# Products of k and v written into the state buffer in SBUF and scanned there in place, with v broadcast a whole step at a time

## The chip, the cores and the metric

The kernel runs on 1 core of one Trainium2 chip. The metric is the device time of one launch in microseconds (us). Engines: PE is TensorE (PEld its weight loads), DVE is VectorE, ACT is ScalarE, POOL is GpSimd, SP issues the DMAs.

## The reference

Input x is 16 sequences of 256 tokens with 512 channels. A first block does self-attention, cross-attention and an MLP. A second block, the one that matters here, is an RWKV-style layer with 32 heads of 16 channels. For every head it keeps a 16x16 state:

```python
x = ref_attention_and_mlp(...)          # stages A and B of the kernel
# second block (stage C)
xa = ln(x); sx = shifted(xa) - xa
xw, xk, xv, xr, xg = xa + sx * (maa_j + mix_j)       # five token mixes
w = exp(-exp(time_decay + tanh(xw @ decay_w1) @ decay_w2))
r, k, v, g = xr @ Wr.T, xk @ Wk.T, xv @ Wv.T, silu(xg @ Wg.T)
def step(s, inp):
    k_l, v_l, w_l, r_l = inp
    a = k_l[..., :, None] * v_l[..., None, :]        # outer product, per head
    out = einsum('bhs,bhst->bht', r_l, faaaa * a + s)
    return a + w_l[..., None] * s, out
y = groupnorm(outs) * g @ Wo.T + x
y = y + sigmoid(xr2 @ fWr.T) * (square(relu(xk2 @ fWk.T)) @ fWv.T)
```

## The kernel before, in words

The program is four blocks in a row: self-attention, cross-attention, the MLP (`phase_b`, ends at about 2410 us) and `phase_c`, the second block. The change is in `phase_c` alone. All data is float32. Channels lie on the 128 partitions in KC = 4 chunks, tokens (T = 256) run along the free dimension, so a tensor of one sequence is 128 x 4 x 256.

`phase_c` walks over the 16 sequences in iterations. Iteration k runs three parts side by side, each for another sequence: "wkv" is the recurrence of sequence k, "back" finishes sequence k-1 (group norm, Wo, the channel mix), "front" prepares sequence k+1 (mixes, w, k, r, v, g), and "norm" begins sequence k+2. An iteration has RS = 16 steps n, one for each value column n of a head. In step n:

- PE broadcasts column n of v over all partitions into the PSUM tensor `vb`, in two matmuls of 512 columns, one per half i (two chunks each), at L1645 (`broadcast_v`). Half 0 stands at the start of PE's step, half 1 in its middle.
- DVE (`recur`, L1468) multiplies a half of `vb` by k in place in PSUM (L1474), then runs two scans of 256 tokens, one per chunk (L1479), s(t+1) = w(t) s(t) + a(t), that read w from SBUF and the product from PSUM and write the states into `S` in SBUF, slot n % 4. It does this for both halves, with other reads between the halves. `scanned` counts halves.
- ACT puts the start state into column 0 of the slot (L1355, `start_state`).
- POOL multiplies the slot by r (L1201) once both halves are scanned.
- PE sums the states of a pair of steps over the channels of a head, three steps behind (L1656, `sum_states`), into the PSUM tensor `acc`.

Everything else of an iteration is spread over the same 16 steps by the table FILLS (L922): for each step, which PSUM units PE fills before and after the middle of the step; `take` goes through the table on PE, ACT and DVE. Each engine works strictly in the order of its program; between engines there are only semaphores. POOL has, besides the multiplication by r, about one further instruction in most steps: the additions of xa to the five mixes (`add_xa`, L1159, steps 0, 1, 4, 5, 7), the group norm (L1164 to L1173, step 2), z times g (L1181, step 3), two additions for the channel mix (L1191), and some more in steps 6, 8, 11, 12, 13, 15. PE waits for most of them: the k projection (L1545, step 3) for the addition of step 1, the transposes of z (L1531, step 4) for the group norm, the product with Wo (L1552, step 5) for z times g.

The order of the four instructions that the change replaces:

```python
nc.vector.tensor_tensor(pair(vb, i), pair(kT[:, par, :, :], i), pair(vb, i), ALU.mult)
nc.vector.drain()
for c in (2 * i, 2 * i + 1):
    op = nc.vector.tensor_tensor_scan(S[:, n % 4, c, 1:T + 1], wT[:, par, c, :], vb[:, c, :],
                                      s0[:, par, c, n:n + 1], ALU.mult, ALU.add)
```

Of the kernel before, what the change touches and what calls it, by code (L numbers as in the profile page):

```python
# [20 lines left out]
ALU = mybir.AluOpType  # L21
# [3 lines left out]
P = 128  # L25
B, T, C = 16, 256, 512
KC = C // P
# [887 lines left out]
def phase_c(nc, d, out, w, dsem):  # L915
# [24 lines left out]
    with ExitStack() as ctx:  # L940
# [21 lines left out]
        s0 = sb("s0", P, 2, KC, RS)  # L962
        S = sb("S", P, 4, KC, T + 1)

# [48 lines left out]
        th_ready, g_used = sem("th_ready"), sem("g_used")  # L1013
        a0_ready, w_ready, vb_filled, scanned = sem("a0_ready"), sem("w_ready"), sem("vb_filled"), sem("scanned")
        z_ready, summed, acc_read = sem("z_ready"), sem("summed"), sem("acc_read")
# [52 lines left out]
        with nc.Block() as block:  # L1068
# [72 lines left out]
            def _(pool):  # L1141
                nc.gpsimd.memset(mix2[:, :, :], 0.0).then_inc(zeros_ready, 1)
                nc.gpsimd.memset(tT[:, :, :], 1.0)
                nc.gpsimd.memset(neghalf[:, :], -0.5)
                nc.gpsimd.memset(gather[:, :], 0.0)
# [50 lines left out]
                def body(k, parts, par):  # L1196
                    for n in range(RS):
                        if "wkv" in parts:
                            pool.wait_ge(a0_ready, step(k, n))
                            pool.wait_ge(scanned, half(k, n, 1))  # L1200
                            nc.gpsimd.tensor_tensor(S[:, n % 4, :, 0:T], S[:, n % 4, :, 0:T], rT[:, par, :, :],  # L1201
                                                    ALU.mult).then_inc(z_ready, 1)
                        if "back" in parts:
                            back(k, n, 1 - par)
                        if "front" in parts and n in (0, 1, 4, 5, 7):
                            add_xa(k, MIX[(0, 1, 4, 5, 7).index(n)])
                        if "norm" in parts:
# [14 lines left out]
            def _(act):  # L1222
# [48 lines left out]
                def move(k, name, par):  # L1271
# [25 lines left out]
                    elif what == "dec2":  # L1297
                        if i == 0 and not before(k, 1):
                            act.wait_ge(scanned, k * 2 * RS)
                        for c in range(2):  # L1300
                            op = nc.scalar.activation(wT[:, other, 2 * i + c, :], channels(name)[:, c, :], ACT.Exp,
                                                      bias=col(w["cols"], "time_decay", 2 * i + c))
                        op.then_inc(done, 1)
                        if i == 1:
                            nc.scalar.drain()
                            nc.scalar.activation(wT[:, other, :, :], wT[:, other, :, :], ACT.Exp, scale=-1.0).then_inc(w_ready, 1)
                    elif what == "k":
# [49 lines left out]
                def body(k, parts, par):  # L1357
                    for n in range(RS):
                        if n > 0:
                            take(k, FILLS[n - 1][1], parts, par)  # L1360
# [16 lines left out]
                        if n == 14 and "norm" in parts:  # L1377
# [4 lines left out]
                            op.then_inc(xxx_scaled, 1)  # L1382
                        if "wkv" in parts:
                            start_state(k, n, par)
                        take(k, FILLS[n][0], parts, par)
# [7 lines left out]
            def _(dve):  # L1393
# [73 lines left out]

                def recur(k, n, i, par):  # L1468

                    if n == 0 and i == 0:  # L1470
                        dve.wait_ge(s0_loaded, 16 * k + 16)
                        dve.wait_ge(w_ready, k + 1)
                    dve.wait_ge(vb_filled, half(k, n, i))
                    nc.vector.tensor_tensor(pair(vb, i), pair(kT[:, par, :, :], i), pair(vb, i), ALU.mult)  # L1474
                    nc.vector.drain()  # L1475
                    if i == 0 and (not first(k) or n >= 4):
                        dve.wait_ge(summed, k * (RS // 2) + ((n - 4) // 2 + 1))
                    for c in (2 * i, 2 * i + 1):
                        op = nc.vector.tensor_tensor_scan(S[:, n % 4, c, 1:T + 1], wT[:, par, c, :], vb[:, c, :],  # L1479
                                                          s0[:, par, c, n:n + 1], ALU.mult, ALU.add)  # L1480
                    op.then_inc(scanned, 1)

                def body(k, parts, par):
                    for n in range(RS):
                        if "wkv" in parts:
                            recur(k, n, 0, par)
                        if n == 1 and "back" in parts:
# [10 lines left out]
                        if "wkv" in parts:  # L1498
                            recur(k, n, 1, par)
                        if n == 2 and "back" in parts:  # L1500
# [12 lines left out]
            def _(pe):  # L1513
# [123 lines left out]
                def broadcast_v(k, n, i, par):  # L1637

                    if n == 0 and i == 0:
                        pe.wait_ge(v_stacked, 32 * k + 32)  # L1640
                        pe.wait_ge(upper_moved, 16 * k + 16)
                    if not first(k) or n > 0:
                        pe.wait_ge(scanned, half(k, n - 1, i))
                    place, slab = n % 2 * 4 + n // 4, (n % 4 // 2 + i) % 2
                    nc.tensor.matmul(pair(vb, i), spread[:, place, :], pair(vhl[:, par, slab, :, :], i),  # L1645
                                     start=True, stop=True).then_inc(vb_filled, 1)

                def sum_states(k, j):
# [4 lines left out]
                    for n in (j, j + 1):  # L1653
                        for i in range(2):
                            tile, o = (n + 2 * i) % 4, n // 4
                            op = nc.tensor.matmul(pair(acc, i)[32 * tile:32 * tile + 32, :, :],  # L1656
                                                  gather[:, 24 - 8 * o:56 - 8 * o], pair(S[:, n % 4, :, 0:T], i),
                                                  start=(o == 0), stop=(o == 3))
                    op.then_inc(summed, 1)

                def body(k, parts, par):
                    for n in range(RS):
                        if "wkv" in parts:
                            broadcast_v(k, n, 0, par)
                        if n % 2 and (n == 1 and "back" in parts or n > 1 and "wkv" in parts):
# [4 lines left out]
                        take(k, FILLS[n][0], parts, par)  # L1670
                        if "wkv" in parts:
                            broadcast_v(k, n, 1, par)
                        take(k, FILLS[n][1], parts, par)
# [82 lines left out]
```

## Time and profile before

| what | us |
|---|---|
| median of 3 runs | 4260.67 (4258.37 to 4265.11) |
| the profiled execution, its own time | 4252.74 |
| its span in the trace | 4250.9 |
| busy in the span: PE, DVE, ACT, POOL | 3730.4, 2998.0, 2057.8, 1742.2 |
| `phase_c`, first POOL multiplication by r to last | 2522.7 to 4173.9 |
| one iteration in the steady stage | 105.6 |
| in it busy: PE, DVE, ACT, POOL (of 106) | 98.5, 84.9, 33.5, 65.3 |

An iteration's length is the distance of two additions at L1489 (3250.15 and 3355.78). The busy times are those of one window of 106 us. The granted TensorE clock is 0.97 to 0.98 of full speed in the steady stage and 0.954 over the span.

### The profile page before, as it was taken

To read this page: it belongs to the slowest core of one execution; us is meant where nothing else is said; L and a number is where in the kernel's file an instruction comes from. 1 tells how busy PE (TensorE), PEld (TensorE's weight loads), DVE (VectorE), ACT (ScalarE), POOL (GpSimd) and SP (SyncE) were. 2 spreads that over 40 slices of the span, in tenths; PEclk is the share of its full clock that TensorE was granted. 3 is DMA by queue.
4 is the path that set the end of the run, shared out by engine and by line. 5 is a ranking of instruction groups with operands and counts; after the bars stand their busy time and mean duration, and the time that the engine had idled before them with its cause. 6 is when DMAs were issued, how large, how long until landed. Compare 5 with 4: busy or idle time off the path is not lost. (4 is left out here: it accounts for less than half of the span.)

```text
span 4250.9 us, 71399 instructions
## 1 busy us (share of the span) xinstructions
PE 3730.4 (88%) x21636; PEld 2882.3 (68%) x21636; DVE 2998.0 (71%) x6732; ACT 2057.8 (48%) x5384; POOL 1742.2 (41%) x1210
## 2 busy tenths in 40 slices
PE   5998998588888886999999778999999999999976
PEld 4777777477777774899999655666666666666643
DVE  5777777477777775556556338888888878888872
ACT  4777777367777675545545322333333333333322
POOL 2444444144444441000000135666666666666652
PEclk9999999799999997999999889999999999999988
DMA  3434434344444443010010210000000000000000
GB/s 110 104 99 109 104 99 104 96 116 118 104 114 110 122 104 116 30 44 30 30 41 33 73 50 18 24 24 23 24 23 24 23 24 23 24 23 23 23 18 15
DMA packets 146611, 256.58 MB, mean 60 GB/s; under 512 B 27184, under 2 KB 32048, under 8 KB 145424
## 3 DMA queue, kind: packets, MB, share of 16 engines
q1 hardware_dynamic: 146448, 254.49, 22.0%
q8 instruction: 92, 1.51, 0.2%
q14 instruction: 71, 0.58, 0.0%
HBM read 107.62 MB, written 33.55 MB: 33 GB/s over the span
## 5 line engine op out<-in xcount | busy, mean ns | idle before, releaser
L1201 POOL TENSOR_TENSOR c_S<-c_S,c_rT 128x1024 f32<-128x1024 f32 x256 | 558.1, 2180 | 458.4 <-DVE c_S L1479 417.6
L1479 DVE TENSOR_TENSOR_SCAN c_S<-c_wT,c_s,c_vb 128x256 f32<-128x256 f32 x1024 | 709.0, 734 | 45.0 <-issue 2.7
L1474 DVE TENSOR_TENSOR c_vb<-c_kT,c_vb 128x512 f32<-128x512 f32 x512 | 352.4, 688 | 286.4 <-PE c_vb L1645 255.6
L348 POOL TENSOR_TENSOR x_prob<-x_prob,x_rsums 128x512 f32<-128x512 f32 x256 | 275.2, 1075 | 477.7 <-DVE x_rsums L510 477.7
L348 POOL TENSOR_TENSOR s_prob<-s_prob,s_rsums 128x512 f32<-128x512 f32 x256 | 275.2, 1075 | 431.0 <-DVE s_rsums L510 431.0
L1645 PE MATMUL c_vb<-c_vhl,c_spread 128*128 128x512 f32 x512 | 300.4, 597 | 73.6 <-DVE c_S L1479 60.6
L404 ACT ACTIVATE x_prob<-x_t,x_tmin 128x256 f32<-128x256 f32 x512 | 256.4, 502 | 218.3 <-DVE x_tmin L503 218.0
L404 ACT ACTIVATE s_prob<-s_t,s_tmin 128x256 f32<-128x256 f32 x512 | 256.5, 502 | 193.9 <-DVE s_tmin L503 193.6
L862 PE MATMUL b_ps<-b_ln_high,b_w_high 128*128 128x256 f32 x1024 | 290.9, 284 | 14.8 <-DVE b_ln_low L804 14.8
L863 PE MATMUL b_ps<-b_ln_low,b_w_high 128*128 128x256 f32 x1024 | 290.8, 284 | 0.0
L864 PE MATMUL b_ps<-b_ln_high,b_w_low 128*128 128x256 f32 x1024 | 290.8, 284 | 0.0
L499 DVE SCALAR_TENSOR_TENSOR x_ps_s<-x_ps_s,x_mask 128x512 f32<-128x512 f32 x256 | 177.8, 695 | 93.7 <-PE x_ps_s L592 72.9
L499 DVE SCALAR_TENSOR_TENSOR s_ps_s<-s_ps_s,s_mask 128x512 f32<-128x512 f32 x256 | 177.6, 694 | 90.3 <-PE s_ps_s L592 62.7
L1159 POOL TENSOR_TENSOR c_xmix<-c_xmix,c_xaT 128x1024 f32<-128x1024 f32 x80 | 174.1, 2176 | 145.8 <-DVE c_xmix L1423 135.1
L602 PE MATMUL x_ps_t<-w_ident,x_prob 128*128 128x128 f32 x1024 | 163.3, 283 | 71.8 <-ACT x_probT L414 62.6
L760 ACT ACTIVATE b_shared<-b_ps,w_cols 128x256 f32<-128x256 f32 x256 | 123.3, 481 | 206.8 <-PE b_ps L864 204.9
L503 DVE CUSTOM_DVE_ANT_0 x_t<-x_ps_s,x_mneg 128x256 f32<-128x256 f32 x512 | 197.1, 422 | 31.0 <-issue 3.3
L503 DVE CUSTOM_DVE_ANT_0 s_t<-s_ps_s,s_mneg 128x256 f32<-128x256 f32 x512 | 197.1, 422 | 29.3
L602 PE MATMUL s_ps_t<-w_ident,s_prob 128*128 128x128 f32 x1024 | 161.8, 281 | 59.7 <-ACT s_probT L414 51.0
L862 PEld LDWEIGHTS b_ps<-b_ln_high,b_w_high 128*128 128x128 f32 x1024 | 197.7, 193 | 15.8 <-ACT b_ln_high L748 15.2
L862 PE MATMUL b_ps<-b_w_high,b_act_high 128*128 128x512 f32 x512 | 201.6, 394 | 5.1 <-DVE b_act_low L825 5.0
L863 PE MATMUL b_ps<-b_w_low,b_act_high 128*128 128x512 f32 x512 | 199.5, 390 | 0.0
(266 smaller groups left out, 10572.4 us busy)
## 6 DMA issues: line engine op xcount, KB each, us to landing
s_stack<-s_parts_qk SPq DMA_DIRECT2D x384, 128.0 KB, 2.4
x_stack<-x_parts_qk SPq DMA_DIRECT2D x384, 128.0 KB, 2.4
s_x_in<-in_x SPq DMA_DIRECT2D x16, 512.0 KB, 3.6
s_xb<-in_x SPq DMA_DIRECT2D x16, 512.0 KB, 4.1
x<-s_x_out SPq DMA_DIRECT2D x16, 512.0 KB, 4.8
x_enc<-in_ctx SPq DMA_DIRECT2D x16, 512.0 KB, 4.4
x_x_in<-x SPq DMA_DIRECT2D x16, 512.0 KB, 3.7
x_xb<-x SPq DMA_DIRECT2D x16, 512.0 KB, 4.1
```

The source lines that it names most:

```text
L348: nc.gpsimd.tensor_tensor(prob[:, h % 4, :, :], prob[:, h % 4, :, :], rsums[:, h, :].unsqueeze(2).to_broadcast([P, TC, T]), ALU.mult).then ...
L404: op = nc.scalar.activation(prob[:, n % 4, tc, :], t[:, n % 2, tc, :], ACT.Exp, bias=tmin[:, n, tc:tc + 1], scale=-1.0, accum_out=psums[:, ...
L499: nc.vector.scalar_tensor_tensor(ps_s[:, n % 2, :, :], ps_s[:, n % 2, :, :], -SCALE, mask[:, :, :], ALU.mult, ALU.mult)
L503: op = nc.vector.tensor_tensor_reduce(out=t[:, n % 2, tc, :], in0=ps_s[:, n % 2, tc, :], in1=mneg[:, tc, :], scale=1.0, scalar=3.0e38, op0 ...
L602: op = nc.tensor.transpose(ps_t[:, h % 2, kc, tc * P:(tc + 1) * P], prob[:, h % 4, tc, kc * P:(kc + 1) * P], w["ident"][:, :])
L862: nc.tensor.matmul(out, sh, mh, start=start, stop=False)
L863: nc.tensor.matmul(out, sh, ml, start=False, stop=False)
L864: return nc.tensor.matmul(out, sl, mh, start=False, stop=stop)
L1201: nc.gpsimd.tensor_tensor(S[:, n % 4, :, 0:T], S[:, n % 4, :, 0:T], rT[:, par, :, :], ALU.mult).then_inc(z_ready, 1)
L1474: nc.vector.tensor_tensor(pair(vb, i), pair(kT[:, par, :, :], i), pair(vb, i), ALU.mult)
L1479: op = nc.vector.tensor_tensor_scan(S[:, n % 4, c, 1:T + 1], wT[:, par, c, :], vb[:, c, :], s0[:, par, c, n:n + 1], ALU.mult, ALU.add)
L1645: nc.tensor.matmul(pair(vb, i), spread[:, place, :], pair(vhl[:, par, slab, :, :], i), start=True, stop=True).then_inc(vb_filled, 1)
```

## The change

1. The product of k and v is now one DVE instruction of 4 x 255 elements per step. It reads k from SBUF and `vb` from PSUM and writes into columns 1 to 255 of the slot of `S` in SBUF. It counts `vb_read`.
2. The scan is one DVE instruction over all 4 x 256 elements, in place in `S`: both of its tensors, w and the products, are now in SBUF. Column 0 of a chunk holds the start state (written by ACT, as before), and column 0 of w is zero, so the carry from the chunk before is dropped. The decays are therefore stored one column to the right (ACT's exponentials write 1:T), and POOL sets column 0 once at the start. The last token's state, which nobody reads, is no longer computed, and `S` loses its 257th column; POOL's multiplication by r now runs over contiguous data.
3. PE's two broadcasts of a step both stand at its start and wait for `vb_read` of the step before, no longer for the scans.
4. The scan waits for ACT's start state, which ACT now writes at the start of its step.

```diff
@@ phase_c, tiles
-        S = sb("S", P, 4, KC, T + 1)
+        S = sb("S", P, 4, KC, T)
@@ pool
+                nc.gpsimd.memset(wT[:, :, :, 0], 0.0)
...
-                            pool.wait_ge(a0_ready, step(k, n))
-                            pool.wait_ge(scanned, half(k, n, 1))
-                            nc.gpsimd.tensor_tensor(S[:, n % 4, :, 0:T], S[:, n % 4, :, 0:T], rT[:, par, :, :],
+                            pool.wait_ge(scanned, step(k, n))
+                            nc.gpsimd.tensor_tensor(S[:, n % 4, :, :], S[:, n % 4, :, :], rT[:, par, :, :],
                                                     ALU.mult).then_inc(z_ready, 1)
@@ scalar
-                            op = nc.scalar.activation(wT[:, other, 2 * i + c, :], channels(name)[:, c, :], ACT.Exp,
+                            op = nc.scalar.activation(wT[:, other, 2 * i + c, 1:T], channels(name)[:, c, 0:T - 1], ACT.Exp,
...
                     for n in range(RS):
+                        if "wkv" in parts:
+                            start_state(k, n, par)
                         if n > 0:
                             take(k, FILLS[n - 1][1], parts, par)
...
-                        if "wkv" in parts:
-                            start_state(k, n, par)
                         take(k, FILLS[n][0], parts, par)
@@ vector
-                def recur(k, n, i, par):
...
-                    dve.wait_ge(vb_filled, half(k, n, i))
-                    nc.vector.tensor_tensor(pair(vb, i), pair(kT[:, par, :, :], i), pair(vb, i), ALU.mult)
+                def products(k, n, par):
...
+                    if not first(k) or n >= 4:
+                        dve.wait_ge(summed, k * (RS // 2) + ((n - 4) // 2 + 1))
+                    dve.wait_ge(vb_filled, half(k, n, 1))
+                    nc.vector.tensor_tensor(S[:, n % 4, :, 1:T], kT[:, par, :, 0:T - 1], vb[:, :, 0:T - 1],
+                                            ALU.mult).then_inc(vb_read, 1)
+
+                def scan(k, n, par):
                     nc.vector.drain()
-                    for c in (2 * i, 2 * i + 1):
-                        op = nc.vector.tensor_tensor_scan(S[:, n % 4, c, 1:T + 1], wT[:, par, c, :], vb[:, c, :],
-                                                          s0[:, par, c, n:n + 1], ALU.mult, ALU.add)
-                    op.then_inc(scanned, 1)
+                    dve.wait_ge(a0_ready, step(k, n))
+                    nc.vector.tensor_tensor_scan(flat(S[:, n % 4, :, :]), flat(wT[:, par, :, :]), flat(S[:, n % 4, :, :]),
+                                                 0.0, ALU.mult, ALU.add).then_inc(scanned, 1)
@@ vector, body
-                            recur(k, n, 0, par)
+                            products(k, n, par)
...
-                            recur(k, n, 1, par)
+                            scan(k, n, par)
@@ tensor
-                        pe.wait_ge(scanned, half(k, n - 1, i))
+                        pe.wait_ge(vb_read, step(k, n - 1))
...
-                            broadcast_v(k, n, 0, par)
+                            for i in range(2):
+                                broadcast_v(k, n, i, par)
...
-                        if "wkv" in parts:
-                            broadcast_v(k, n, 1, par)
```

DVE, steps 1 and 2 of an iteration with all parts, before the change (L1489 adds the bonus to `acc`, L1423 reads a mix unit, the SCALAR_TENSOR_TENSOR rows of c_S are the scans, L1493 is the variance of the group norm):

```order
L1474 TENSOR_TENSOR c_vb<-c_kT,c_vb 128x512
L1479 SCALAR_TENSOR_TENSOR c_S<-c_wT,c_s,c_vb 128x256 x2
L1489 TENSOR_TENSOR c_b<-c_acc,c_bonusT 128x1024
L1421 ISA
L1423 TENSOR_TENSOR c_xmix<-c_ps,c_sx 128x512
L1421 REGISTER_ALU
L1423 TENSOR_TENSOR c_xmix<-c_ps,c_sx 128x512
L1473 REGISTER_ALU
L1474 TENSOR_TENSOR c_vb<-c_kT,c_vb 128x512
L1479 SCALAR_TENSOR_TENSOR c_S<-c_wT,c_s,c_vb 128x256 x2
```

The same place with the change:

```order
L1478 TENSOR_TENSOR c_S<-c_kT,c_vb 128x4x255
L1493 TENSOR_TENSOR c_b<-c_acc,c_bonusT 128x1024
L1424 ISA
L1426 TENSOR_TENSOR c_xmix<-c_ps,c_sx 128x512
L1424 REGISTER_ALU
L1426 TENSOR_TENSOR c_xmix<-c_ps,c_sx 128x512
L1483 REGISTER_ALU
L1484 SCALAR_TENSOR_TENSOR c_S<-c_wT,c_S 128x1024
```

The bonus addition and the two reads of a mix unit now stand behind one product and ahead of the whole scan; before, they stood behind half of both.

PE, the same two steps before the change (L1656 sums states, L1582 fills a mix unit, L1604 fills y):

```order
L1645 MATMUL c_vb<-c_vhl,c_spread 128x512
L1656 MATMUL c_acc<-c_S,c_gather 32x512 x4
L1582 MATMUL c_ps<-c_tT,c_mix 128x256 x2
L1630 REGISTER_ALU
L1582 MATMUL c_ps<-c_tT,c_mix 128x256 x2
L1643 REGISTER_ALU
L1645 MATMUL c_vb<-c_vhl,c_spread 128x512
L1630 REGISTER_ALU
L1604 MATMUL c_ps<-c_centred,c_b 128x128 x4
```

With the change:

```order
L1649 MATMUL c_vb<-c_vhl,c_spread 128x512 x2
L1660 MATMUL c_acc<-c_S,c_gather 32x512 x4
L1586 MATMUL c_ps<-c_tT,c_mix 128x256 x2
L1634 REGISTER_ALU
L1586 MATMUL c_ps<-c_tT,c_mix 128x256 x2
L1634 REGISTER_ALU
L1608 MATMUL c_ps<-c_centred,c_b 128x128 x4
```

The second broadcast of the step moved from PE's middle to its start. POOL's instructions stand in the same order as before.

## Rows read from the trace of the kernel before

**Rows 1.** The page: span, and busy time of each engine.
```profile
span 4250.9 us, 71399 instructions
PE 3730.4 (88%) x21636; PEld 2882.3 (68%) x21636; DVE 2998.0 (71%) x6732; ACT 2057.8 (48%) x5384; POOL 1742.2 (41%) x1210
```
**Rows 2.** Windows: one iteration; steps 10 to 15; steps 0 to 9; around phase_c's start.
```profile
2720.00:2826.00 106.00, 98.52 (x429) 65.45 (x428) 84.85 (x136) 33.47 (x77) 65.33 (x38) 0.98 0.08 25
...
3303.50:3350.50 47.00, 44.19 (x176) 28.06 (x174) 35.00 (x55) 15.11 (x37) 27.55 (x15) 0.96 0.11 28
3350.50:3409.00 58.50, 53.81 (x253) 36.99 (x252) 49.84 (x79) 18.36 (x40) 37.76 (x23) 1.00 0.06 19
...
2300.00:2500.00 200.00, 161.34 (x870) 137.78 (x868) 70.87 (x122) 74.69 (x170) 25.79 (x19) 0.90 0.21 73
```
**Rows 3.** Waits of PE, 2720 to 4100 us (13 iterations): total us, times, longest.
```profile
PE c_vb L1645 <- DVE c_S L1479: 39.3, 17, 2.8
PE c_ps L1604 <- DVE c_xmix L1423: 21.8, 13, 2.1
PE c_ps L1531 <- DVE c_xmix L1423: 20.2, 13, 1.6
PE c_ps L1587 <- DVE c_xmix L1423: 8.1, 8, 1.0
```
**Rows 4.** One line's instructions: duration in ns, min/median/max, first and last start.
```profile
L1479 DVE TENSOR_TENSOR_SCAN c_S<-c_wT,c_s,c_vb x1024: 719/736/751, 2517.6 to 4173.1; 128x256 f32<-128x256 f32 x171
L1474 DVE TENSOR_TENSOR c_vb<-c_kT,c_vb x512: 671/695/697, 2516.8 to 4171.6; 128x512 f32<-128x512 f32 x171
L1489 DVE TENSOR_TENSOR c_b<-c_acc,c_bonusT x16: 1196/1198/1225, 2616.1 to 4178.2; 128x1024 f32<-128x1024 f32 x16
```
**Rows 5.** Groups by line on POOL, 2720 to 4100 us: busy us, mean ns.
```profile
L1201 POOL TENSOR_TENSOR c_S<-c_S,c_rT 128x1024 f32<-128x1024 f32 x211 | 460.1, 2181 | 356.8 <-DVE c_S L1479 318.4 <-ACT c_S L1355 38.4
L1159 POOL TENSOR_TENSOR c_xmix<-c_xmix,c_xaT 128x1024 f32<-128x1024 f32 x65 | 141.5, 2177 | 93.8 <-DVE c_xmix L1423 93.8
L1181 POOL TENSOR_TENSOR c_b<-c_b,c_g2T 128x1024 f32<-128x1024 f32 x13 | 30.7, 2362 | 14.8 <-ACT c_b L1267 14.8
```
**Rows 6.** MLP stage: durations of L814, and the timeline at two places.
```profile
L814 DVE TENSOR_TENSOR b_shared<-b_shared x128: 691/693/2793, 1685.0 to 2388.5; 128x512 f32<-128x512 f32 x128
...
1684.58 2.61 POOL L715 TENSOR_TENSOR b_xb<-b_xb,b_row_b 128x1024 f32<-128x1024 f32 x1 [35.91 <-DMA b_x_in<-x]
1685.00 2.74 DVE L814 TENSOR_TENSOR b_shared<-b_shared 128x512 f32<-128x512 f32 x1
...
2368.35 0.69 DVE L814 TENSOR_TENSOR b_shared<-b_shared 128x512 f32<-128x512 f32 x1
2368.82 2.49 POOL L720 TENSOR_TENSOR b_xb<-b_xb,b_row_b 128x1024 f32<-128x1024 f32 x1 [19.09 <-DMA b_xb<-x]
```
**Rows 7.** Timeline of one iteration, steps 1 to 5: start us, us, engine, line.
```profile
3354.48 1.39 DVE L1479 TENSOR_TENSOR_SCAN c_S<-c_wT,c_s,c_vb 128x256 f32<-128x256 f32 x2
...
3356.90 1.28 DVE L1423 TENSOR_TENSOR c_xmix<-c_ps,c_sx 128x512 f32<-128x512 f32 x2
...
3358.26 2.18 POOL L1159 TENSOR_TENSOR c_xmix<-c_xmix,c_xaT 128x1024 f32<-128x1024 f32 x1 [2.77 <-DVE c_xmix L1423]
...
3363.40 1.19 DVE L1493 TENSOR_REDUCE c_gvar<-c_b 128x64 f32<-128x1024 f32 x1
...
3366.20 3.72 PE L1545 MATMUL c_ps<-c_xmix,c_Wk 128*128 128x256 f32 x16
...
3369.15 0.30 POOL L1164 TENSOR_TENSOR c_gtmp<-c_grstd 128x64 f32<-128x64 f32 x1
...
3370.92 1.93 POOL L1173 TENSOR_TENSOR c_b<-c_b,c_grstd 128x1024 f32<-128x1024 f32 x1
...
3373.00 1.06 PE L1531 MATMUL c_ps<-w_ident,c_b 128*128 128x128 f32 x8 [0.50 <-POOL c_b L1173]
...
3374.08 1.93 ACT L1267 ACTIVATE c_b<-c_ps,w_cols 128x256 f32<-128x256 f32 x4
...
3378.91 3.70 PE L1552 MATMUL c_ps<-c_Wo,c_b 128*128 128x512 f32 x8
```

More of the change, by code:

```diff
@@ L1013, in phase_c @@
         th_ready, g_used = sem("th_ready"), sem("g_used")
-        a0_ready, w_ready, vb_filled, scanned = sem("a0_ready"), sem("w_ready"), sem("vb_filled"), sem("scanned")
+        a0_ready, w_ready, vb_filled, vb_read = sem("a0_ready"), sem("w_ready"), sem("vb_filled"), sem("vb_read")
+        scanned = sem("scanned")
         z_ready, summed, acc_read = sem("z_ready"), sem("summed"), sem("acc_read")
@@ L1298, in move @@
                         if i == 0 and not before(k, 1):
-                            act.wait_ge(scanned, k * 2 * RS)
+                            act.wait_ge(scanned, k * RS)
                         for c in range(2):
-                            op = nc.scalar.activation(wT[:, other, 2 * i + c, :], channels(name)[:, c, :], ACT.Exp,
+                            op = nc.scalar.activation(wT[:, other, 2 * i + c, 1:T], channels(name)[:, c, 0:T - 1], ACT.Exp,
                                                       bias=col(w["cols"], "time_decay", 2 * i + c))
@@ L1305, in move @@
                             nc.scalar.drain()
-                            nc.scalar.activation(wT[:, other, :, :], wT[:, other, :, :], ACT.Exp, scale=-1.0).then_inc(w_ready, 1)
+                            nc.scalar.activation(wT[:, other, :, 1:T], wT[:, other, :, 1:T], ACT.Exp, scale=-1.0).then_inc(w_ready, 1)
                     elif what == "k":
@@ L1466, in take @@
                                 dve.sem_inc(emptied["dve"], 1)
-                def recur(k, n, i, par):
-                    if n == 0 and i == 0:
-                        dve.wait_ge(s0_loaded, 16 * k + 16)
+                def products(k, n, par):
+                    if n == 0:
                         dve.wait_ge(w_ready, k + 1)
-                    dve.wait_ge(vb_filled, half(k, n, i))
-                    nc.vector.tensor_tensor(pair(vb, i), pair(kT[:, par, :, :], i), pair(vb, i), ALU.mult)
-                    nc.vector.drain()
-                    if i == 0 and (not first(k) or n >= 4):
-                        dve.wait_ge(summed, k * (RS // 2) + ((n - 4) // 2 + 1))
-                    for c in (2 * i, 2 * i + 1):
-                        op = nc.vector.tensor_tensor_scan(S[:, n % 4, c, 1:T + 1], wT[:, par, c, :], vb[:, c, :],
-                                                          s0[:, par, c, n:n + 1], ALU.mult, ALU.add)
-                    op.then_inc(scanned, 1)
+                    if not first(k) or n >= 4:
[4 more added lines that the diff above has]
+                def scan(k, n, par):
+                    nc.vector.drain()
+                    dve.wait_ge(a0_ready, step(k, n))
+                    nc.vector.tensor_tensor_scan(flat(S[:, n % 4, :, :]), flat(wT[:, par, :, :]), flat(S[:, n % 4, :, :]),
+                                                 0.0, ALU.mult, ALU.add).then_inc(scanned, 1)
                 def body(k, parts, par):
@@ L1656, in sum_states @@
                             op = nc.tensor.matmul(pair(acc, i)[32 * tile:32 * tile + 32, :, :],
-                                                  gather[:, 24 - 8 * o:56 - 8 * o], pair(S[:, n % 4, :, 0:T], i),
+                                                  gather[:, 24 - 8 * o:56 - 8 * o], pair(S[:, n % 4, :, :], i),
                                                   start=(o == 0), stop=(o == 3))
```

## The prediction

> **What bounds the kernel now.** I read the page first, then windows over `phase_c`, then the waits of PE, then durations by line, and last the timeline of one iteration. The page [rows 1] says only that PE is the busiest engine, 88% of 4250.9 us; the share that counts is that of the changed stage. In one iteration there [rows 2] (its first row; columns PE, PEld, DVE, ACT, POOL) PE is busy 98.5 of 106 us, DVE 84.9, POOL 65.3. So PE bounds the stage, with some 7 us of idle time per iteration. The waits [rows 3] say who causes it: over 13 iterations the four largest add up to 89.4 us, 6.9 us per iteration, and all four end with a DVE instruction, a scan or the read of a mix unit. DVE is late at a few crowded places, PE is full elsewhere. These 6.9 us are all that a faster DVE can bring back.
>
> **What the change takes off DVE.** Before, a step is twice a product of 0.69 us [rows 4] and two scans that together take 1.39 us [rows 7], with 0.07 us between: 4.3 us. After, there is one product and one scan. The product has the form of L1489 (one input in PSUM, one in SBUF, output in SBUF, 1024 elements): 1.20 us [rows 4]. A scan of 1024 elements is in no row. From the two tensor-tensor rows, 512 elements cost 695 ns and 1024 cost 1198, so some 0.19 us of an instruction do not depend on its size; a scan of 256 at 736 ns then has (736 - 190) / 256 = 2.13 ns per element, and 1024 elements take 2.19 + 0.19 = 2.38 us. The bounds are four times the slope only, 2.2 us, and four whole scans, 2.94 us; I take 2.38, since the fixed part was seen to be paid once in the other instruction. The new step is 1.20 + 0.07 + 2.38 = 3.65 us, 0.65 less, 10.4 us per iteration. The Trainium skill's page "DVE: opcode table, instruction layouts, handler registers and perf-mode slots" (Feedback) says that the built-in scan program runs at half throughput. This speaks for a scan time proportional to elements; the row of 736 ns agrees, and by the page's rule alone my 2.38 us would not change by more than 0.1 us.
>
> **What the change adds: two SBUF inputs.** The old scan and both products have one input in PSUM. Their durations hardly vary, 719 to 751 ns and 671 to 697 ns [rows 4], while POOL is busy 62% of that time. So they never wait for POOL. The new scan reads w and the products both from SBUF. The trace has one DVE line of that kind beside a large POOL instruction: L814 in the MLP stage. Its median is 693 ns, its maximum 2793 [rows 6]. The timeline shows why: started at 1685.00 inside a POOL instruction that ran from 1684.58 to 1687.19, it took 2.74 us and ended at 1687.74, that is it did its 0.69 us after POOL was through. The other direction shows weakly: a POOL instruction issued at 2368.82 while L814 ran to 2369.04 took 2.49 us. I read it as: such a DVE instruction and a POOL instruction exclude each other, and the handover costs next to nothing. The Trainium skill says the same and more, page "SBUF — State Buffer" (Who interferes with whom): whichever of the two is issued first holds the shared port pair for its whole length, and the other blocks fully. By this rule POOL would also wait out a whole scan of 2.38 us, not a few tenths; the rows show this only for an overlap of 0.2 us. If POOL never waited, only DVE's side of what follows would be paid, and the time would come out near the lower end of my main case.
>
> **The sum over one iteration.** Time in which the shared path is held: POOL's 65.3 us [rows 2] and 16 scans of 2.38, 38.1 us: 103.4. One addition: POOL's multiplication by r takes 2.18 us today on data with a gap after each 256 columns, as does L1159; L1181, whose operands are all contiguous, takes 2.36 [rows 5]. The changed multiplication is contiguous, so it may cost 0.18 more, 16 x 0.18 = 2.9 us (between 0 and 2.9; I take it in full, since the row of the same layout says so). That makes 106.3 us of exclusive work in an iteration of 105.6 us. It is not spread evenly. In steps 0 to 9 (58.5 us today) POOL has 37.8 us, the ten scans 23.8 and the layout 1.8: 63.4, so 4.9 us do not fit even if packed without a gap. In steps 10 to 15 (47 us today) it is 27.6 + 14.3 + 1.1 = 43.0 [rows 2], and PE's 44.2 us bound it; little can be made good there.
>
> Then the chain, which I follow through steps 1 to 5 [rows 7], "then" being today's time.
> - The two reads of a mix unit end at 3358.18; now the product of 1.20 replaces a product and two scans of 2.15 ahead of them, so 0.95 earlier, 3357.2. At this moment the scan of step 1 and POOL's addition L1159 (then 3358.26) are both ready, and one must wait for the other. With the scan first: scan to 3359.6, addition to 3361.8, multiplication by r of step 1 to 3364.1.
> - DVE's next: two reads 1.28, product 1.20, the reduction 1.19 and its 0.2 us follower: 3363.5. The scan of step 2 waits for POOL to 3364.1 and ends at 3366.5. Only then POOL's next addition, to 3368.7, which the k projection on PE awaits (then 3366.20): 2.5 us late.
> - POOL's multiplication of step 2, to 3371.0. The scan of step 3 is due since 3369.5 and goes first, to 3373.4; the group norm (small instructions from 3369.15 to 3370.92, then 1.93) ends at 3377.1 where it ended before 3373.0, the start of the transposes: 4.1 us late. With the group norm ahead of the scan, 1.7 late.
> - The evacuations of 1.93 us, a scan, the multiplication of step 3 and z times g put the Wo product (then 3378.91) at 82.5 to 84.3, 3.6 to 5.4 us late.
>
> PE stands in all these waits, so the delay is the iteration's. From step 5 on nearly each step has again one POOL instruction besides the multiplication, and by the same working the offset stays at 4 to 6 until step 10; about 3 more come in steps 11 to 13, where the sums of states wait for a POOL multiplication that stands behind a scan and a mix addition. I take **8 us per iteration**. Lower bound: the 4.9 us of the packed sum less the 3.0 us per iteration that PE loses today to scans (39.3 / 13, rows 3), 1.9. Upper bound: in steps 0 to 9 each scan stands in a row with 2 POOL instructions, about 6.9 us per step, 69 instead of 58.5, and 2 more at step 13: 12.5. Fifteen iterations' worth (16, of which the first and last lack a part): 8 x 15 = 120 us.
>
> What costs nothing or little: the two broadcasts together keep their PE time; DVE waits 0.25 us longer for the second, covered wherever PE is ahead. The wait of the product for `summed` is met whenever `vb` is filled, since PE sums before it broadcasts. ACT's start state moved forward in its step, its wait is on a sum that PE did before; without that cover it costs 0.2 us on DVE. One memset at the start, under 0.2 us. The DMAs are untouched.
>
> So the profiled execution of 4252.7 us becomes 4373; the median of the runs shown is 8 us above that execution, and I give 4377 for it.
>
> **The rivals.**
> 1. *DVE's relief wins, faster.* If the in-place scan does not exclude POOL (it is another instruction than L814), only the relief of 10.4 us is left, and PE's DVE waits go: at most 6.9, of which I give back two thirds, 4.6 x 15 = 69 us: 4192. For it: POOL has not been seen to hold up a scan. Against it: L814 was held for the whole of a POOL instruction, and the old scans escape by their PSUM input. The same side is reached if POOL loses every race but PE's slack of a step covers it (from 4.9 us of delay per iteration down to none). Chance 0.2.
> 2. *Both cancel.* Packing is near the lower bound and the earlier reads (0.95 us at each crowded place) pay for it: 1.9 us of delay less 2: about 4261. Chance 0.06.
> 3. *The clock.* If PE idles more, its clock may fall. At the change of stages PE was busy 161 of 200 us and granted 0.90 [rows 2]; steady iterations have 0.98. At 0.90 PE's 98.5 us grow by 8.8 us, on top of the delay perhaps half: 4377 + 66 = 4443. Chance 0.08.
> 4. *The scan costs more than its elements say* (2.94 us, the upper bound): 16 x 0.56 = 9 us more per iteration of exclusive work, delay 15 instead of 8: 4482. Chance 0.05.
>
> My forecast has the remaining 0.61. Slower in all is 0.74. A measurement of this kernel tells some 0.2%, 8.5 us, from no change.
>
> **Range.** The main case alone goes from 1.9 to 12.5 us per iteration: 4289 to 4448. To leave out no more than 2 in 10 the range also takes in the case of no change: 4240 to 4450. Left out are the greater part of rival 1, and rival 4.
>
> **What would show it.** Scans in the new trace: a minimum near 2.4 us and a good part of them far longer, up to 4.6 and more, where a POOL instruction was under way; POOL's additions lengthened to 4 us or more in the other direction; the product at 1.20; POOL's multiplication at 2.36; DVE busy near 95 us of an iteration instead of 85; PE idle from 7 to some 14 us, waiting for POOL's additions, the group norm and z times g; an iteration of 113 to 114 us. If the scans all last 2.4 us and POOL's instructions 2.2, I am wrong and rival 1 is right. If PE's busy time rises instead of its idle time, it is the clock.

## The result, and the profile after

The changed kernel takes 4355.06 us (median of 4 runs, 4347.67 to 4363.29) against 4259.76 us for the kernel before: ratio 1.0222, 95% interval 1.0200 to 1.0244, 95 us slower. The profiled execution took 4358.8 us, 106 more than that of before.

The page of the changed kernel, its span and the busy time of each engine, answering [rows 1]:

```profile
span 4357.0 us, 69639 instructions
PE 3784.5 (87%) x21636; PEld 2904.1 (67%) x21636; DVE 3051.9 (70%) x5708; ACT 2058.3 (47%) x5384; POOL 2039.6 (47%) x1211
```

POOL, which executes one instruction more than before (the memset), is busy for 297 us more. Some 46 us of that are the new layout of its multiplication (256 times 0.18 us, see below). DVE has 1024 instructions fewer and is busy for 54 us more, though its scans alone should have saved time. The rest on both engines is instructions that stand and wait.

Durations of the new scan, the new product, POOL's multiplication by r and POOL's mix additions in the changed kernel (ns, min/median/max), answering [rows 4, 5]:

```profile
L1484 DVE TENSOR_TENSOR_SCAN c_S<-c_wT,c_S x256: 2291/2958/4344, 2518.3 to 4279.6; 128x1024 f32<-128x1024 f32 x128
...
L1478 DVE TENSOR_TENSOR c_S<-c_kT,c_vb x256: 1155/1217/1219, 2516.9 to 4277.7; 128x1020 f32<-128x1020 f32 x128
...
L1204 POOL TENSOR_TENSOR c_S<-c_S,c_rT x256: 2337/2361/4397, 2520.6 to 4281.9; 128x1024 f32<-128x1024 f32 x128
...
L1163 POOL TENSOR_TENSOR c_xmix<-c_xmix,c_xaT x80: 2156/2182/4182, 2444.6 to 4143.3; 128x1024 f32<-128x1024 f32 x80
```

A free scan takes 2.29 us; half of them take 2.96 or more. The product, with one input in PSUM, stays between 1.16 and 1.22. A large POOL instruction that meets a scan is stretched, to 4.2 or 4.4 us at most.

The timeline of the changed kernel shows both directions (start us, us, engine, line):

```profile
3191.29 2.18 POOL L1163 TENSOR_TENSOR c_xmix<-c_xmix,c_xaT 128x1024 f32<-128x1024 f32 x1 [3.15 <-DVE c_xmix L1426]
3191.37 4.25 DVE L1484 TENSOR_TENSOR_SCAN c_S<-c_wT,c_S 128x1024 f32<-128x1024 f32 x1 [0.16 <-issue]
3195.54 1.26 DVE L1426 TENSOR_TENSOR c_xmix<-c_ps,c_sx 128x512 f32<-128x512 f32 x2
...
3196.33 2.57 PE L1591 MATMUL c_ps<-c_xmix,c_decay_w 128*64 128x256 f32 x8 [3.14 <-DVE c_xmix L1426]
...
3206.08 2.30 DVE L1484 TENSOR_TENSOR_SCAN c_S<-c_wT,c_S 128x1024 f32<-128x1024 f32 x1 [0.16 <-issue]
3206.39 2.10 POOL L1174 TENSOR_TENSOR c_grstd<-c_grstd,c_gtmp 128x64 f32<-128x64 f32 x1
...
3218.59 2.36 POOL L1204 TENSOR_TENSOR c_S<-c_S,c_rT 128x1024 f32<-128x1024 f32 x1
...
3218.97 4.12 DVE L1484 TENSOR_TENSOR_SCAN c_S<-c_wT,c_S 128x1024 f32<-128x1024 f32 x1 [0.16 <-ACT c_S L1358]
...
3220.89 4.18 POOL L1163 TENSOR_TENSOR c_xmix<-c_xmix,c_xaT 128x1024 f32<-128x1024 f32 x1
```

At 3191 a POOL addition is 0.08 us ahead of the scan. The scan then takes 4.25 us: the 2.10 that POOL still has to go and its own 2.29 make 4.39, so 0.14 of it overlaps. The mix reads behind it on DVE start at 3195.54, and PE, which needs the PSUM unit that they empty, idles for 3.14 us. At 3206 a POOL instruction of 64 columns, one of the small ones of the group norm [rows 7] that take some 0.3 us when nothing holds them, waits out a scan and shows 2.10. At 3218.97 a scan waits behind the multiplication, and then the next addition, issued at 3220.89, waits behind that scan.

Windows of three whole iterations, the changed kernel's and that of before (columns PE, PEld, DVE, ACT, POOL, then the granted clock), answering [rows 2]:

```profile
3076.50:3414.30 337.80, 307.93 (x1273) 202.38 (x1273) 265.69 (x211) 100.83 (x232) 253.98 (x111) 0.94 0.08 22
```

```profile
3038.95:3355.78 316.83, 296.30 (x1272) 197.85 (x1272) 254.60 (x402) 100.63 (x231) 195.46 (x111) 0.97 0.08 23
```

By the additions at L1489 and L1493 (3038.71 to 3355.78, and 3076.53 to 3414.31, three iterations each) an iteration went from 105.7 to 112.6 us, 6.9 more. PE's busy time per iteration went from 98.8 to 102.6, so its idle time from 6.9 to 10.0. More than half of the 6.9 us, 3.8, is therefore busy time of the same matmuls, beside a granted clock of 0.94 instead of 0.97. An estimate from these rows agrees: what the clock lacks to full speed is 0.06 of 112.6 us, 6.8, against 0.03 of 105.7 us, 3.2 before, 3.6 more. Three windows of 4 us right after the start of the timeline above show where the clock falls (same columns):

```profile
3192.80:3196.80 4.00, 0.86 (x4) 0.33 (x3) 4.00 (x4) 2.41 (x4) 1.77 (x2) 1.00 0.00 0
3196.80:3200.80 4.00, 4.00 (x12) 2.43 (x11) 3.76 (x4) 0.52 (x2) 3.37 (x2) 0.59 0.02 4
3200.80:3204.80 4.00, 4.00 (x15) 1.77 (x13) 3.62 (x4) 1.48 (x3) 2.04 (x1) 0.50 0.00 0
```

PE idles for 3.14 us behind the held scan, and then, though fully busy, is granted half of its clock, 1.2 GHz; eight matmuls at L1586 take 3.78 us at 3198.83, against 1.89 at 3237.23, where the clock is 1.00. Not every idle stretch is followed by this: in the kernel before PE is busy 2.33 of the 4 us from 3294.20 on, and the clock stays at 1.00.

Waits of PE in the changed kernel, 2720 to 4100 us (about 12.3 iterations), answering [rows 3]:

```profile
PE c_ps L1591 <- DVE c_xmix L1426: 40.7, 13, 3.1
PE c_ps L1535 <- ACT c_xmix L1262: 32.2, 12, 3.6
PE c_ps L1549 <- POOL c_b L1195: 30.2, 12, 2.6
PE c_ps L1535 <- POOL c_b L1177: 8.4, 7, 1.2
PE c_ps L1549 <- POOL c_xmix L1163: 4.7, 9, 0.6
```

The wait for scans, 39.3 us before, is gone. In its place stand a mix read held behind a long scan (3.3 us per iteration), the normalisation of the next sequence on ACT (2.6), which awaits two tiny POOL instructions, and POOL's additions for the channel mix (2.5), of which each took 4.16 us on average, against 2.18 before.

### The profile page after: what moved, and what is told of

The parts are those of the page before. It is cut to its first block and busy times, and to the rows that moved or that the text cites. A ratio compares the mean times of both kernels' runs of the same rounds, so it can differ in the third digit from the quotient of the medians.

```text
span 4357.0 us, 69639 instructions
## 1 busy us (share of the span) xinstructions
PE 3784.5 (87%) x21636; PEld 2904.1 (67%) x21636; DVE 3051.9 (70%) x5708; ACT 2058.3 (47%) x5384; POOL 2039.6 (47%) x1211
## 5 line engine op out<-in xcount | busy, mean ns | idle before, releaser
L1484 DVE TENSOR_TENSOR_SCAN c_S<-c_wT,c_S 128x1024 f32<-128x1024 f32 x256 | 773.9, 3023 | 40.1 <-issue 31.4
L1204 POOL TENSOR_TENSOR c_S<-c_S,c_rT 128x1024 f32<-128x1024 f32 x256 | 622.2, 2431 | 290.9 <-DVE c_S L1484 289.5
L1478 DVE TENSOR_TENSOR c_S<-c_kT,c_vb 128x1020 f32<-128x1020 f32 x256 | 309.4, 1209 | 321.1 <-PE c_vb L1649 312.0
L1163 POOL TENSOR_TENSOR c_xmix<-c_xmix,c_xaT 128x1024 f32<-128x1024 f32 x80 | 211.8, 2647 | 104.4 <-DVE c_xmix L1426 93.8
L1649 PE MATMUL c_vb<-c_vhl,c_spread 128*128 128x512 f32 x512 | 217.7, 507 | 22.5 <-DVE c_S L1478 15.2
```

The source lines that it names most:

```text
L1163: nc.gpsimd.tensor_tensor(xj, xj, xaT[:, :, 1:T + 1], ALU.add).then_inc(xj_ready, 1)
L1204: nc.gpsimd.tensor_tensor(S[:, n % 4, :, :], S[:, n % 4, :, :], rT[:, par, :, :], ALU.mult).then_inc(z_ready, 1)
L1478: nc.vector.tensor_tensor(S[:, n % 4, :, 1:T], kT[:, par, :, 0:T - 1], vb[:, :, 0:T - 1], ALU.mult).then_inc(vb_read, 1)
L1484: nc.vector.tensor_tensor_scan(flat(S[:, n % 4, :, :]), flat(wT[:, par, :, :]), flat(S[:, n % 4, :, :]), 0.0, ALU.mult, ALU.add).then_inc( ...
```

## The experiments

All ratios are to the kernel before, from runs on the same chip. The kernel before had medians of 4255.22 us in the runs with `e1`, `e6` and `e2`, 4256.92 with `e3`, `e4` and `e7`, 4257.46 with `e8` to `e10`, and 4259.76 with the changed kernel, so a difference in us between two of these groups is uncertain by up to 5 us.

**The order alone: products and four scans in PSUM.** `e1_psum4` keeps the changed order but not the operands:

```diff
-                    nc.vector.tensor_tensor(S[:, n % 4, :, 1:T], kT[:, par, :, 0:T - 1], vb[:, :, 0:T - 1],
-                                            ALU.mult).then_inc(vb_read, 1)
+                    nc.vector.tensor_tensor(flat(vb), flat(kT[:, par, :, :]), flat(vb), ALU.mult)
...
+                    for c in range(KC):
+                        op = nc.vector.tensor_tensor_scan(S[:, n % 4, c, 1:T + 1], wT[:, par, c, :], vb[:, c, :],
+                                                          s0[:, par, c, n:n + 1], ALU.mult, ALU.add)
...
-                        pe.wait_ge(vb_read, step(k, n - 1))
+                        pe.wait_ge(scanned, step(k, n - 1))
```

> The changed order of the work (one product of 1024 elements per step, both broadcasts at the start of PE's step, the bonus addition and mix reads between product and scans) with the products kept in PSUM and four scans of 256 from there, as before; the broadcasts wait for the scans. No DVE instruction of the recurrence has two SBUF inputs. Theory (scan and POOL exclude each other): scans stay at 0.73 us, POOL's multiplication at 2.18 us without a tail, and the time is that of the kernel before or a little under, 4200 to 4290 us. Rival (the loss comes from the order: a whole-step vb that is buffered once makes PE and DVE wait for each other): the loss stays, 4330 us or more, although no scan is stretched.

Measured: 4308.72 us, ratio 1.0122 (1.0102 to 1.0143), between the two. POOL's multiplication is at 2.18 us on average and the additions at 2.17: no exclusion. But the order does cost: PE waits 105.0 us over 13 iterations for the scans, as vb can only be refilled when the last of four is through. The rival holds part of the truth: a whole-step vb that is freed after the scans, with the changed order around it, costs 54 us when DVE's work is not shortened.

**The single scan, fed from PSUM.** `e6_psum1` stores v one column to the right, so that vb can hold the start state and the products:

```diff
+                    nc.vector.tensor_copy(vb[:, :, 0], s0[:, par, :, n])
+                    nc.vector.tensor_tensor(vb[:, :, 1:T], kT[:, par, :, 0:T - 1], vb[:, :, 1:T], ALU.mult)
...
-                    nc.vector.tensor_tensor_scan(flat(S[:, n % 4, :, :]), flat(wT[:, par, :, :]), flat(S[:, n % 4, :, :]),
+                    nc.vector.tensor_tensor_scan(flat(S[:, n % 4, :, :]), flat(wT[:, par, :, :]), flat(vb),
                                                  0.0, ALU.mult, ALU.add).then_inc(scanned, 1)
```

> The single scan of 1024 kept, but fed from PSUM: v is stored one column to the right so that the product can be written in place in vb, VectorE copies the start state into column 0 of vb, and the scan reads w from SBUF and vb from PSUM; the broadcasts wait for the scan. Theory (exclusion needs two SBUF inputs): the scan is constant near 2.3 us while POOL runs beside it, POOL's additions at 2.18 us, and the time falls below that of before, 4170 to 4250 us. Rival (a scan of 1024 elements is itself slow beside POOL, or long scans delay POOL's multiplication): scans of 2.3 to 4.4 us as in the changed kernel and 4330 us or more.

Measured: 4256.39 us, ratio 1.0003 (0.9993 to 1.0013). The durations are as the theory says:

```profile
L1484 DVE TENSOR_TENSOR_SCAN c_S<-c_wT,c_vb x256: 2285/2287/2289, 2511.4 to 4172.4; 128x1024 f32<-128x1024 f32 x128
```

All 256 scans lie within 4 ns, beside the same POOL. The time missed the 4170 to 4250 that I gave: DVE is busy 314.5 of 424 us, 74%, against 80% before [rows 2], but PE still waits 96.0 us over 13 iterations for vb. One scan instead of four is worth 52 us in this order (against `e1_psum4`), net of a copy of 0.17 us per step and of POOL's multiplication, which takes 2.36 us here and 2.18 there.

**The second SBUF input alone.** Two kernels that differ in one operand. The control makes the broadcasts wait for the scan; the other then reads the multiplier from vb. It computes the recurrence with v in place of the decay.

```diff
-                        pe.wait_ge(vb_read, step(k, n - 1))
+                        pe.wait_ge(scanned, step(k, n - 1))
```

```diff
-                    nc.vector.tensor_tensor_scan(flat(S[:, n % 4, :, :]), flat(wT[:, par, :, :]), flat(S[:, n % 4, :, :]),
+                    nc.vector.tensor_tensor_scan(flat(S[:, n % 4, :, :]), flat(vb), flat(S[:, n % 4, :, :]),
```

> The changed kernel, with the broadcasts of the next step waiting for the scan instead of the product: control for the next run. Both theories: vb comes later by a scan, at most 1 us per step at the crowded steps; 4355 to 4420 us. Scans 2.3 to 4.4 us long as in the changed kernel.

> As the control before it, but the scan takes its multiplier from vb in PSUM in place of w in SBUF, so it has one SBUF input; the recurrence then computes with v in place of the decay. Nothing else differs. Theory (two SBUF inputs exclude POOL): all scans within 0.1 us of 2.3 us, POOL's additions back at 2.18 us, the time 100 to 180 us below the control, 4190 to 4280 us. Rival (writing products into SBUF and scanning in place is what costs, or the order): scans stay as long as in the control and the time within 20 us of it.

Measured: control 4417.2 us (1.0382, 1.0365 to 1.0400), with vb as the multiplier 4256.75 us (1.0000, 0.9990 to 1.0009): 160 us for one operand. The scan and POOL's mix addition in the control:

```profile
L1484 DVE TENSOR_TENSOR_SCAN c_S<-c_wT,c_S x256: 2290/2374/4426, 2515.8 to 4332.9; 128x1024 f32<-128x1024 f32 x128
...
L1163 POOL TENSOR_TENSOR c_xmix<-c_xmix,c_xaT x80: 2162/2175/4188, 2444.3 to 4188.9; 128x1024 f32<-128x1024 f32 x80
```

and with vb as multiplier, in place in S all the same:

```profile
L1484 DVE TENSOR_TENSOR_SCAN c_S<-c_vb,c_S x256: 2290/2291/2292, 2509.8 to 4167.0; 128x1024 f32<-128x1024 f32 x128
...
L1163 POOL TENSOR_TENSOR c_xmix<-c_xmix,c_xaT x80: 2160/2172/2189, 2438.6 to 4035.4; 128x1024 f32<-128x1024 f32 x80
```

The tails vanish on both engines at once. Products in SBUF, scanned in place, cost nothing by themselves: 4256.75 us, beside 4256.39 for `e6_psum1`, which keeps them in PSUM. Both inputs in SBUF beside a busy POOL cost 160 us; the slower clock is part of that, since the control is granted 0.94 over 424 us and the other 0.98. The control also prices the change's other half: freeing vb after the product instead of after the scan gains 4417 - 4355 = 62 us (68 by the two ratios).

**POOL's load.** The multiplication by r cut to 8 of 256 columns in the changed kernel and in that of before (the rest of the products with r is left out in both):

```diff
-                            nc.gpsimd.tensor_tensor(S[:, n % 4, :, :], S[:, n % 4, :, :], rT[:, par, :, :],
+                            nc.gpsimd.tensor_tensor(S[:, n % 4, :, 0:8], S[:, n % 4, :, 0:8], rT[:, par, :, 0:8],
```

> The changed kernel with POOL's multiplication by r cut to 8 of the 256 columns of each chunk; the rest of the products with r is left out. The order and all waits stay. Theory (POOL and the scans exclude each other and together fill the iteration): exclusive work falls from 106 us by 16 x 2.2 = 35 us, so the time falls by 80 us or more, to 4190 to 4270 us; some scans stay long beside POOL's additions. Rival (the loss is the order of products, scans and broadcasts, or the longer single scan): POOL's multiplication is not waited for, and the time stays at 4340 us or more.

> The same cut in the kernel before, as control. Both theories: POOL holds up little there (only the group norm behind one multiplication), so 4230 to 4258 us. If it fell by 80 us as well, the cut would say nothing on the exclusion.

Measured: changed 4194.34 us (0.9848, 0.9832 to 0.9864), before 4231.79 us (0.9943, 0.9925 to 0.9960). The cut takes 161 us off the changed kernel and 25 off the other. With this load gone, the change is a gain of 37 us, and its granted clock is 0.98 again:

```profile
2720.00:3144.00 424.00, 400.97 (x1749) 264.62 (x1749) 355.52 (x293) 139.87 (x317) 158.71 (x157) 0.98 0.08 23
```

PE is then busy 401.0 of 424 us, against 388.3 in the same window of the changed kernel. The wait for the mix read at L1426 is as large as before the cut (40.8 us): it comes from the scan that meets POOL's addition, not its multiplication.

**The layout.** `e4_padded` gives S and w 257 columns per chunk, so POOL's multiplication has its gaps again:

```diff
-        wT = sb("wT", P, 2, KC, T)
+        wT = sb("wT", P, 2, KC, T + 1)
...
-        S = sb("S", P, 4, KC, T)
+        S = sb("S", P, 4, KC, T + 1)
```

> The changed kernel with 257 columns per chunk in S and in w (a zero multiplier in the added column), so that POOL's multiplication reads S with a gap again; the scan has 1028 elements. Theory: the multiplication goes back from 2.36 to 2.18 us, the scan gains 0.01; 2.9 us less exclusive work per iteration, of which half or more shows: 4310 to 4335 us. Rival (POOL has slack): 4345 to 4365 us.

Measured: 4331.3 us (1.0169, 1.0141 to 1.0196), 24 us less than the changed kernel. The multiplication's median is 2177 ns against 2361. That is 16 x 0.18 = 2.9 us of POOL's work per iteration, and 24 / 15 = 1.6 us of it shows. The four runs lie 19 us apart (4324.14 to 4343.01), so the 1.6 is rough.

**Broadcasts in the middle of the step.** `e7_psum1_mid` is `e6_psum1` with both broadcasts behind PE's first fill:

```diff
                         take(k, FILLS[n][0], parts, par)
+                        if "wkv" in parts:
+                            for i in range(2):
+                                broadcast_v(k, n, i, par)
                         take(k, FILLS[n][1], parts, par)
```

> The single scan from PSUM of the earlier run (4256 us), with both broadcasts of a step moved behind PE's first fill of the step. PE waited there 7.4 us per iteration for scans. Theory (those waits are a matter of place; DVE's load is 10 us smaller than before): half to two thirds of them go, 4180 to 4215 us. Rival (the loop broadcast, product, scan is itself too long at the crowded steps): 4240 us or more.

Measured: 4530.83 us (1.0636, 1.0619 to 1.0654), a clear miss for the theory, and far above the 4240 from which the rival began. The wait for scans fell to 14.0 us, but others came:

```profile
PE c_ps L1602 <- DVEq L1434: 35.8, 11, 3.3
PE c_ps L1608 <- DVE c_xmix L1426: 34.2, 11, 3.1
PE c_ps L1535 <- DVE c_xmix L1426: 21.7, 11, 2.0
PE c_acc L1660 <- POOL c_S L1206: 20.4, 12, 1.7
```

DVE works in order: the mix reads that PE waits for stand behind a product or scan, and these now start half a PE step later. DVE idles 484 us of 1380 for vb, and is late all the same. This is read from the waits; no run takes it apart. The granted clock is 0.89 over 424 us here, so part of the loss is slower matmuls.

**Toward a better version.** In the kernel before, the group norm stands behind a multiplication on POOL, so I moved it ahead, in that kernel (`e9_before_gn`) and in `e6_psum1` (`e10_psum1_gn`); the third kernel (`e8_psum_halves`) joins the move with the order of before and one scan of 512 from PSUM per half, v stored one column to the right as in `e6_psum1`.

```diff
+                        if n == 2 and "back" in parts:
+                            group_norm(k)
                         if "wkv" in parts:
```

```diff
...
+                    nc.vector.tensor_copy(vb[:, 2 * i:2 * i + 2, 0], s0[:, par, 2 * i:2 * i + 2, n])
+                    nc.vector.tensor_tensor(pair(vb, i)[:, :, 1:T], pair(kT[:, par, :, :], i)[:, :, 0:T - 1], pair(vb, i)[:, :, 1:T], ALU.mult)
...
+                    nc.vector.tensor_tensor_scan(flat(pair(S[:, n % 4, :, :], i)), flat(pair(wT[:, par, :, :], i)), flat(pair(vb, i)),
+                                                 0.0, ALU.mult, ALU.add).then_inc(scanned, 1)
```

> The kernel before with one thing moved: POOL does the group norm of step 2 ahead of its multiplication by r of that step. Theory (POOL is a bound at one place of the kernel before: the chain there runs multiplication, group norm, transposes): the group norm starts 1.5 to 2 us earlier in each iteration, 4225 to 4250 us. Rival (PE's wait there, 5.7 us over 13 iterations, is all that is to be had): 4250 to 4260 us.

> The single scan from PSUM (4256 us) with the same move of the group norm. PE waits there for vb, not for the group norm, by its trace. Theory: no more than 10 us of gain, 4240 to 4260 us. Rival (the group norm bounds it as well): 4225 to 4240 us.

> The order of the kernel before (half a step at a time, so that one half of vb is filled while the other is in use), with one scan of 512 from PSUM per half instead of two of 256, VectorE copying the start states into vb, and the group norm moved. DVE per half: copy 0.17, product 0.69, scan about 1.24, against 0.69 and 1.39: nearly equal, so the theory expects the time of the kernel before with the moved group norm, within 10 us. Rival (an extra dependent instruction costs a full drain): 4260 us or more.

Measured: moved in the kernel before 4249.4 us (0.9981, 0.9971 to 0.9991), a gain of 8 us that lies where the two expectations meet and does not tell them apart; in `e6_psum1` 4259.37 us (1.0004, 0.9993 to 1.0014), nothing; in halves with one scan each 4240.13 us (0.9952, 0.9936 to 0.9969). The last beats both kernels, by 0.5% and 2.6%. Its DVE rows:

```profile
L1479 DVE TENSOR_TENSOR_SCAN c_S<-c_wT,c_vb 128x512 f32<-128x512 f32 x424 | 517.4, 1220 | 36.8 <-issue 1.5
L1475 DVE TENSOR_TENSOR c_vb<-c_kT,c_vb 128x510 f32<-128x510 f32 x423 | 288.9, 683 | 0.0
...
L1474 DVE COPY c_vb<-c_s 128x2 f32<-128x2 f32 x423 | 66.8, 158 | 255.8 <-PE c_vb L1644 230.3 <-issue 24.4
```

Copy, product and scan of a half are 0.16 + 0.68 + 1.22 = 2.06 us, as against 0.69 + 1.39 = 2.08 before: nearly equal, as expected. What gives the last 9 us against the kernel with only the group norm moved was not separated; POOL no longer waits for ACT's start state there, and its multiplication has the contiguous layout.

## Why the prediction was right

The direction and its cause were right; 4377 was forecast and 4355 measured, with 117 us of loss for 95. (4373 plus 8 is 4381; the forecast of 4377, and the rivals that start from it, are 4 us under its own sum.) That the number is so near is partly luck: errors of both signs cancel in it, as the points below show.

- *DVE's relief.* The scan was forecast at 2.38 us and is 2.29. Scans of 512 at 1.220 us and of 1024 at 2.287, both from PSUM, give 2.08 ns per element and 0.15 us fixed, against my 2.13 and 0.19; the scan of 256, from which I took the slope, took 0.05 more than that line gives. The product takes 1.22, forecast 1.20. The relief is real: it shows as 52 us between `e1_psum4` and `e6_psum1`. The gain of 37 us with POOL's multiplication cut is that of the whole change, the earlier refill of vb included.
- *Exclusion.* Both directions are shown, by the timeline, and by 160 us between two kernels that differ in one operand. My reading of the few rows of L814 [rows 6] carried over to the scan. That POOL waits out a whole scan, which rows of before could not show and the Trainium skill states ("SBUF — State Buffer", Who interferes with whom), is now seen: 4.18 us for an addition of 2.18. POOL bore more of the waiting than I said: per iteration DVE is busy 88.6 us (forecast near 95, before 84.9), POOL 84.7 (before 65.2).
- *The layout.* Forecast 0.18 us per multiplication, measured 0.18. I took all of the 2.9 us per iteration as lost; 1.6 of it is.
- *The sum.* 8 us per iteration were forecast, 6.9 came. The walk put the scan of step 1 first; the trace shows POOL's addition first and the scan held (3191.37), so the delay reached PE by DVE's next mix read. The place to measure from is PE's sum of states just before the bonus addition, since the addition itself now comes earlier, 1.24 us after the start of that sum (3187.55, 3188.79) where it came 2.86 after it (3352.92, 3355.78). From that sum to the start of the Wo product it was 26.0 us before (to 3378.91) and is 31.2 now (to 3218.78): 5.2 late, or 4.3 in the mean of eleven iterations (26.4 and 30.6), against my 3.6 to 5.4. From there to the same sum of the next iteration it was 79.2 us and is 82.1, 2.9 more, against my "about 3". Both sizes were right, but the second for the wrong wait: the sums of states wait 0.4 us in all for POOL. PE waits there for the channel mix additions, 2.5 us per iteration, and for the normalisation, 2.6, behind small POOL instructions held by scans; the 3.0 us per iteration of waits for scans that went away pay for a part of them.
- *The place of the loss.* I forecast PE's idle time at some 14 us, doubled; it went from 6.9 to 10.0, and 3.8 us are longer matmuls at a granted clock of 0.94. My forecast put all 8 us at waiting and nothing at the clock; the waiting is 3.1, less than half of that, and the clock makes up for most of the rest. So my third rival, at a milder level (0.90 there), is part of the result, and here the near hit is luck. That the clock follows from the waits is seen at one place in the windows above and supported by `e2b_vb_decay` and `e3a_after_small_mult`, which are back at 0.98. `e3a_after_small_mult` keeps the wait of 3.1 us for the mix read and the fall behind it (0.59 from 2930.00 to 2934.00), but not the later waits. No run here holds the clock fixed to price it alone.
- *The term that I set at nothing.* The earlier refill of vb is not nothing: 62 us of gain (against the control), 4.1 per iteration. I had counted it in the lower bound only, at 3.0. With it the loss can be told in steps: order 54, one scan -52, second SBUF input 160, earlier refill -62. That these make 100 proves nothing more: each step starts at the kernel where the last one ended, so they must add up to 4355.06 less 4255.22, and the 95 measured differ from that only by the median of the kernel before in its own runs. The price of a step can be another in another order.

Rival 1 gave 4192 us for a scan that does not meet POOL. `e2b_vb_decay`, at 4257, has no such meeting but a later refill; less the 62 us of the refill it would be 4195. This is an estimate and not shown: the 62 us were measured where scans are held up, and may be fewer where none is. That kernel, both at once, was not made: the multiplier would be overwritten while it is read.

## What to carry to other kernels

Before moving an operand of a VectorE instruction from PSUM to SBUF, look at what GpSimd does in the meantime: an instruction that was immune by its PSUM input can become one that excludes it. What to compare is then the sum of both loads with the length of the loop, here 106 of 105.6 us by the forecast, not the instruction's own time; and where the waits reach TensorE, its clock can fall as well; longer matmuls were 3.8 of the 6.9 us per iteration here. The trace of before often holds a witness elsewhere in the program, as a maximum far above the median. Where two engines work in order beside each other, it also pays to ask which of them frees the buffer of the third: here that was worth 62 us, beside 52 for the shorter scan.

## What the runs showed that was not expected

- POOL instructions of a few columns can pay for most of a scan; the one of 2 columns that scales the shift of the layer norm took 197 ns in the kernel before and 857 on average in the changed one:

```profile
L1158 POOL TENSOR_TENSOR c_ln_shift<-c_ln_shift,c_ln_rstd 128x2 f32<-128x2 f32 x24 | 20.6, 857 | 3.4
```

- A DVE instruction with one SBUF input waited as well. The addition of epsilon to 64 columns, in SBUF, took 0.20 us in the kernel before and 1.11 on average in the changed one; at 3199.13 it lies inside a POOL addition that ends at 3200.18:

```profile
3198.02 2.16 POOL L1163 TENSOR_TENSOR c_xmix<-c_xmix,c_xaT 128x1024 f32<-128x1024 f32 x1
3199.13 1.10 DVE L1499 TENSOR_SCALAR c_gvar<-c_gvar 128x64 f32<-128x64 f32 x1
```

- The same POOL multiplication of 1024 elements takes 2.36 us where both operands are contiguous and 2.18 where one has a gap of a column after each 256 (`e4_padded`). Why was not looked into.
- The granted clock over the same 424 us was 0.98 with PE busy 396.6 us (in halves with one scan each), 0.94 with 388.3 (changed) and 0.89 with 370.7 (broadcasts in the middle). It does not go by PE's busy time alone: `e4_padded` has 394.9 us at 0.93, `e6_psum1` 394.3 at 0.98. A slower clock makes the same matmuls longer, so busy time is here in part its result.
